# Cross-attention moved into the attention steps of the next batch

## The chip, the core and the metric

The program runs on one core of one Trainium2 chip. The time is the device time of one execution in microseconds; the number for a kernel is the median of its runs. The engines are called TensorE (PE in the profile; PEld is its weight load), VectorE (DVE), ScalarE (ACT), GpSimd (POOL) and SyncE (SP, which only issues DMAs here).

## The reference

A post-norm decoder layer in float32 over 4 batches of 512 rows by 1024 columns:

```python
x = layernorm(x + attn(x))                 # 32 heads, causal, low-rank queries and keys, out @ w_out
x = layernorm(x + xattn(x, ctx, ctx, mask))
x = layernorm(x + ffn(x))                  # int8-valued weights, bf16 activations

def xattn(q, k, v, mask):                  # 32 heads of 32, 8 key-value groups, 64 context rows
    scores = einsum('bsgrd,btgd->bgrst', q, k) / sqrt(32) + mask
    return einsum('bgrst,btgd->bsgrd', softmax(scores), v)
```

The mask is 512 x 64 and the same for every batch and head. Products are float32: each operand is split into a high part (fp32r) and a low part, and a product is the sum of three matmuls (`PASSES`).

## The kernel before

It has four blocks with a barrier after each: the projections of batch 0; the attention of all batches; cross-attention; the feed-forward network.

The attention block is a loop over `STEPS`, written out at build time. There are 128 heads to do (4 batches by 32 heads); step n turns the probabilities of head n and multiplies them by the values, computes the scores of head n+1, the queries of head n+2, and the output product of head n-2, which VectorE adds to `y` in SBUF. In this text b = n // 32 is the batch and l = n % 32 the step within it. Every engine runs its own list of these steps in order. The order of TensorE in a step is: `turn_probs` (three PSUM banks tA, tB, tC), `queries` (bank q, and in even steps a bank rope), `scores` (three banks of their own), pieces of the projections of the next batch in some steps (pj, pk), `outputs` (four banks o0 to o3) and `values` (av).

All but the scores use a ring of five PSUM banks. `ring_uses(n)` lists the uses in TensorE's order, and use number k has bank k % 5. `claim(name)` makes TensorE wait until the use five places earlier has been read out ("drained") by the engine that reads it last. So the place of a use in the list decides for whom TensorE waits. ScalarE's step: copies the high parts of tA to tC and q, then the four exponentials of the softmax of head n+1 (with `rotate`, four copies out of rope, between the second and the third in even steps), then `normalise`, then the rest. VectorE's step: the low parts, the four maxima of the softmax, the reciprocal of the sums, which waits for all four exponentials, then the low parts of projected pieces, then four times `add_out`, then the low part of av. GpSimd does the rotation of the queries in even steps (`r_turn`, `r_sum`) and the low parts of the projection inputs (`px`: 2048 columns, `pw`: 1024 columns).

At l = 3 SyncE stores `y` of the batch before to HBM (`y_dram`) and loads the next batch's x in its place.

The cross-attention block (lines 957 to 1257) is a software pipeline over the 16 row tiles of 128 rows, all engines in step: load `y`, statistics (`stats`), normalise (`x1`), turn, 24 score matmuls, copy out with the scale (ScalarE), add the mask (GpSimd), maximum (VectorE), subtract it (GpSimd), exponential (ScalarE), turn 16 blocks, split, values, turn back, divide by the sums (`outputs`), add to x1 (GpSimd), statistics, normalise, store to `x2_dram`. The weights of the feed-forward block are loaded meanwhile. `kb` and `vb` hold keys and values of one batch, laid out so that one matmul does the four heads of a group.

Of the kernel before, what the change touches and what calls it, by code (L numbers as in the profile page):

```python
# [12 lines left out]
ALU = mybir.AluOpType  # L13
# [44 lines left out]
RING0, RING = 3, 5  # L58


def ring_uses(n):
# [23 lines left out]
USE = {name: k for k, name in enumerate(u for n in range(-3, N + 2) for u in ring_uses(n))}  # L85
# [10 lines left out]
def decoder_program(nc, x, xT, wdn, wdm, wqp, wqr, wvp, rope_tab, ident_in, cmask_in, ctx_in, ctxT, mask4, wg_in, wu_in, wd_in,  # L96
                    inv_g, inv_u, inv_i, s_g, s_u, s_d, out):
    y_dram = nc.dram_tensor("y_dram", (NB, P, DM), F32, kind="Internal").ap()
    y_tiles = y_dram.rearrange("(a b) p d -> a p b d", a=BATCHES)
# [20 lines left out]
    with ctx:  # L120
# [42 lines left out]
        pw_at = place["at"]  # L163
        pw_raw = [sb(f"pw_raw{k}", [P, KX, P], F32) for k in range(2)]
        pw = [[sb(f"pw_hi{k}", [P, KX, P], F32R), sb(f"pw_lo{k}", [P, KX, P], F32R, at=pw_at + 4 * KX * P * k)] for k in range(2)]
        k_full = sb("k_full", [P, HS], F32)
        k_sum = sb("k_sum", [P, HS], F32, at=place["at"] - 4 * HS)
        k_turn = sb("k_turn", [P, HS], F32)

        assert kvf_end <= place["at"], (kvf_end, place["at"])  # L170
# [4 lines left out]
        kc_at = SBUF_END - 4 * (BATCHES * GROUPS * CTX + BATCHES * (GROUPS // 2) * VCOL)  # L175
        assert px_at <= kc_at
        kc_raw = sb("kc_raw", [P, BATCHES, GROUPS, CTX], F32, at=kc_at)
        vb_raw = sb("vb_raw", [P, BATCHES, GROUPS // 2, VCOL], F32, at=kc_at + 4 * BATCHES * GROUPS * CTX)
        ffn_raw_at = kc_at - 3 * 4 * KX * FF
# [4 lines left out]
        vb_zero, kv_raw = sem("vb_zero"), sem("kv_raw")  # L184
# [15 lines left out]
        s_store = sem("s_store")  # L200
# [4 lines left out]
            "nk_full", "nk_cos", "nk_turn", "nk_sin", "nk_sum", "nk_hi", "nk_lo"))  # L205

# [95 lines left out]
        STEPS = range(-3, N + 2)  # L302
# [4 lines left out]
        with nc.Block() as block:  # L307
            @block.sync
            def _(sp):
# [43 lines left out]
                def step(n):  # L353
# [26 lines left out]
                    if 0 <= n and b + 1 < BATCHES:  # L380
                        c = b + 1
                        if l == 1:
                            sp.dma_start(px_raw[:], xT[c][:, :, 0:HS]).then_inc(px_ld, 16)
                            load_piece(c, 0)
                            load_piece(c, 1)
                        for (sh, mm), s in PIECE_STEP.items():
                            if s == l:
# [4 lines left out]
                                if k == OUTS - 1:  # L392
                                    sp.dma_start(px_raw[:], xT[c][:, :, HS:SEQ]).then_inc(px_ld, 16)
                    if 0 < b and l == 3 and n < N + 2:

                        for i in range(SB):
                            drained_of(("o", HEADS * b - 1, i))
                            drained_of(("o", HEADS * b - 2, i))
                        sp.dma_start(y_tiles[b - 1], y[:, (b - 1) % 2]).then_inc(s_store, 16)
                        if b + 1 < BATCHES:  # L400
                            sp.wait_ge(s_store, 16 * b)
                            sp.dma_start(y[:, (b + 1) % 2], x[b + 1]).then_inc(s_y[(b + 1) % 2], 16)
                    if n == HEADS * (BATCHES - 1) + 4:
                        sp.wait_ge(vb_zero, 3)
                        for c in range(BATCHES):
                            for r in range(REP):
                                sp.dma_start(kc_raw[XD * r:XD * r + XD, c],
                                             ctxT[c].rearrange("(g d) t -> d g t", d=XD)).then_inc(kv_raw, 16)
                            for k in range(2):
                                sp.dma_start(vb_raw[CTX * k:CTX * k + CTX, c, :, XD * k:XD * k + XD],  # L410
                                             ctx_in[c].rearrange("t (q k d) -> k t q d", k=2, d=XD)[k]).then_inc(kv_raw, 16)
                for n in STEPS:
                    step(n)
                for i in range(SB):
                    drained_of(("o", N - 1, i))
                    drained_of(("o", N - 2, i))
                sp.dma_start(y_tiles[BATCHES - 1], y[:, (BATCHES - 1) % 2]).then_inc(s_store, 16)

            @block.tensor
            def _(pe):  # L420
# [135 lines left out]

                def step(n):
# [11 lines left out]
                    if 0 <= n and b + 1 < BATCHES:  # L569
# [3 lines left out]
                        for sh, s in TURN_STEP.items():  # L573
                            if s == l:
                                turn_latents(b + 1, sh)
                    if 2 <= n < N + 2:
                        outputs(n)
# [6 lines left out]
            def _(act):  # L584
# [86 lines left out]
                def next_batch(c, l):  # L671

                    for sh in range(2):
                        if l == (6, 18)[sh]:
# [4 lines left out]
                    for (sh, m), s in PIECE_STEP.items():  # L679
                        k = OUTS * sh + M_ORDER.index(m)  # L680
                        if l == s - 2:
# [4 lines left out]
                            nc.scalar.copy(pw[k % 2][0][:], pw_raw[k % 2][:]).then_inc(pw_hi_done, 1)  # L686

                def step(n):
# [4 lines left out]
                    if 0 <= m < N:  # L693
                        nc.scalar.copy(qlat[0][:, m % 2, :], full(("q", m))).then_inc(q_hi, 1)
                    softmax_exp(n + 1, lambda: rotate(m // 2) if 0 <= m < N and m % 2 == 0 else None)
                    absorbed_high(n)
                    if 0 <= n + 1 < N:
                        normalise(n + 1)
                    if 0 <= m < N and m % 2 == 0:
# [25 lines left out]
            def _(dve):  # L725
# [78 lines left out]

                def step(n):
# [19 lines left out]
                    if late:  # L825
# [3 lines left out]
                        for sh, s in TURN_STEP.items():  # L829
                            if s == l:  # L830
                                latents_low(b + 1, sh)
                    for i in range(SB):
# [7 lines left out]
                    if 0 <= n < N:  # L840
                        name = ("av", n)
                        dve.wait_ge(av_hi, n + 1)
                        lo(outT[1][:, n // 2 % 2, n % 2, :], ring_ap(name), outT[0][:, n // 2 % 2, n % 2, :], drained[bank_of(name)])
                for n in STEPS:
# [3 lines left out]
            def _(pool):  # L848
                def step(n):
# [9 lines left out]
                    if 0 <= n and b + 1 < BATCHES:  # L859
# [13 lines left out]
                        for sh in range(2):  # L873
                            if l == (6, 18)[sh]:
                                pool.wait_ge(px_hi_done, 2 * b + sh + 1)
                                nc.gpsimd.tensor_tensor(px[1][:], px_raw[:], px[0][:].bitcast(F32), ALU.subtract).then_inc(px_split, 1)
                        for (sh, mm), s in PIECE_STEP.items():
                            k = OUTS * sh + M_ORDER.index(mm)
                            if l == s - 2:
# [7 lines left out]
                    if n == HEADS * (BATCHES - 1) + 2:  # L887
                        nc.gpsimd.memset(vb_raw[:], 0.0).then_inc(vb_zero, 1)
                        pool.wait_ge(vb_zero, 1)
                        for k in range(2):  # L890
                            nc.gpsimd.memset(vb_raw[CTX * k:CTX * k + CTX, :, :, 2 * XD + k:2 * XD + k + 1], 1.0).then_inc(vb_zero, 1)
                        pool.wait_ge(vb_zero, 3)
                for n in STEPS:
                    step(n)

        place["at"] = tail_base
        kb = [sb(f"kb{i}", [P, GROUPS, XCOL], F32R) for i in range(2)]
        vb = sb("vb", [P, 2, GROUPS // 2, VCOL], F32R)
        yin = sb("yin", [P, 2, DM], F32)
        mk = sb("mk", [P, 4, CTX], F32)  # L900
        x1 = sb("x1", [P, 4, DM], F32)
# [668 lines left out]
```

## Time and profile before

| | |
|---|---|
| runs | 2766.3, 2768.56, 2770.86 us; median 2768.56 |
| the profiled execution | 2771.35 us, its span 2769.6 us |
| granted TensorE clock, mean | 0.955 |
| busy share of the span | PE 91%, PEld 78%, DVE 67%, ACT 53%, POOL 24% |

The page gives 40 slices of the span, of some 69 us each, and each digit is a tenth:

```profile
PE   7899999999999999999999999999997566657887
DVE  3566666666666656666566666666665799968887
POOL 0122112101111121002112101001000566556654
PEclk8999999999999999999999999999999777778999
```

The first slice holds the projections of batch 0; from there to slice 31 runs attention, then cross-attention to about slice 36, then the feed-forward network. A granted clock of 1.0 means 2.4 GHz and 0.5 means 1.2 GHz; a value between is a mean over the two. In the rows below, "[x <-E]" at the end of a line is the idle time of that engine before it and what ended it.

### The profile page before, as it was taken

Reading aid. Unit: us, or ns where it says so; the run is one execution under the profiler, and the core shown is the slowest. Engines: PE = TensorE matmul, PEld = TensorE weight load, DVE = VectorE, ACT = ScalarE, POOL = GpSimd, SP = SyncE. Lnnn points to the kernel's source line nnn. Section 1 sums busy time; section 2 is a strip of 40 time slices with the busy share of each in tenths; the row PEclk is TensorE's granted clock in tenths of the full one; section 3 lists DMA queues with packets and bytes.
Section 4 is the critical chain, followed back from the end, with each engine's and each line's share of the span. In section 5 each row is a group of like instructions: output and inputs, shape, how many; then the busy total and the mean of one; then the engine's idle time right before and its main releaser. Section 6 shows DMA issues by size and latency. Waiting matters only on the chain. (4 is left out here: it accounts for less than half of the span.)

```text
span 2769.6 us, 37975 instructions
## 1 busy us (share of the span) xinstructions
PE 2522.7 (91%) x13656; PEld 2156.6 (78%) x13656; DVE 1844.6 (67%) x3489; ACT 1456.9 (53%) x3196; POOL 661.8 (24%) x388
## 2 busy tenths in 40 slices
PE   7899999999999999999999999999997566657887
PEld 5788888888888888888888888888886454535775
DVE  3566666666666656666566666666665799968887
ACT  3566566556555565556555556556553454543221
POOL 0122112101111121002112101001000566556654
PEclk8999999999999999999999999999999777778999
DMA  5345454444533432353333335433333221112232
GB/s 197 133 151 166 162 172 144 144 135 170 177 111 111 141 122 96 117 191 125 117 120 128 105 101 156 126 107 111 117 111 115 112 87 55 46 58 79 100 106 76
DMA packets 172095, 339.08 MB, mean 122 GB/s; under 512 B 22544, under 2 KB 80144, under 8 KB 168976
## 3 DMA queue, kind: packets, MB, share of 16 engines
q1 hardware_dynamic: 171920, 336.78, 36.2%
q8 instruction: 106, 1.74, 0.3%
q14 instruction: 69, 0.57, 0.1%
HBM read 259.13 MB, written 77.59 MB: 122 GB/s over the span
## 5 line engine op out<-in xcount | busy, mean ns | idle before, releaser
L539 PE MATMUL ps<-wvo,outT 128*128 128x512 f32 x3072 | 735.8, 395 | 6.1 <-DVE cq L783 4.5
L539 PEld LDWEIGHTS ps<-wvo,outT 128*128 128x128 f32 x3072 | 568.4, 188 | 132.5 <-issue 11.8
L617 ACT ACTIVATE prob<-ps,nmax 128x512 f32<-128x512 f32 (+3 forms) x512 | 267.7, 525 | 396.7 <-DVE nmax L759 392.5
L856 POOL TENSOR_TENSOR r_turn<-r_turn,sin 128x512 f32<-128x512 f32 x64 | 82.7, 1292 | 1367.7 <-ACT r_turn L602 1367.7
L803 DVE TENSOR_TENSOR y<-ps,y 128x512 f32<-128x512 f32 x512 | 329.4, 680 | 91.3 <-PE ps L539 90.2
L453 PE MATMUL ps<-cq,wabs 128*128 128x512 f32 x1152 | 299.9, 405 | 4.8 <-DVE wabs L731 4.8
L624 ACT ACTIVATE prob<-prob,rinv 128x512 f32<-128x512 f32 (+3 forms) x512 | 246.1, 552 | 55.6 <-DVE rinv L824 55.6
L553 PEld LDWEIGHTS ps<-pT,kv 128*128 128x128 f32 x1536 | 247.2, 188 | 32.0 <-ACT k_turn L655 4.9
L759 DVE TENSOR_REDUCE nmax<-ps 128x1 f32<-128x512 f32 (+3 forms) x512 | 251.6, 491 | 17.4
L553 PE MATMUL ps<-pT,kv 128*128 128x512 f32 (+3 forms) x1536 | 260.4, 319 | 2.4 <-ACT k_turn L655 2.4
L453 PEld LDWEIGHTS ps<-cq,wabs 128*128 128x128 f32 x1152 | 209.5, 191 | 44.2 <-DVE wabs L731 5.2
L731 DVE TENSOR_TENSOR pT<-ps,pT 128x512 fp32r<-128x512 f32 (+1 forms) x384 | 206.3, 592 | 6.8 <-ACT pT L591 6.8
L718 ACT CAST outT<-ps 128x512 fp32r<-128x512 f32 x128 | 74.9, 585 | 245.3 <-PE ps L553 245.1
L731 DVE TENSOR_TENSOR outT<-ps,outT 128x512 fp32r<-128x512 f32 x128 | 88.5, 691 | 139.5 <-ACT outT L718 137.9
L437 PE MATMUL ps<-ident,prob 128*128 128x128 f32 x1280 | 166.1, 277 | 11.2 <-ACT prob L624 11.2
L755 DVE TENSOR_TENSOR ps<-ps,cmask 128x128 f32<-128x128 f32 x512 | 150.0, 293 | 39.2 <-PE ps L486 35.9
L591 ACT CAST pT<-ps 128x512 fp32r<-128x512 f32 (+1 forms) x384 | 173.8, 533 | 1.1 <-PE ps L437 1.1
L483 PE MATMUL ps<-kvT,qlat 128*128 128x512 f32 (+3 forms) x512 | 165.4, 323 | 0.0
L485 PE MATMUL ps<-kr,q_rope 128*128 128x512 f32 (+3 forms) x512 | 165.2, 323 | 0.0
L484 PE MATMUL ps<-kvT,qlat 128*128 128x512 f32 (+3 forms) x512 | 164.7, 322 | 0.0
L486 PE MATMUL ps<-kr,q_rope 128*128 128x512 f32 (+3 forms) x512 | 164.2, 321 | 0.0
L482 PE MATMUL ps<-kvT,qlat 128*128 128x512 f32 (+3 forms) x512 | 158.1, 309 | 1.2 <-DVE q_rope L731 1.2
(178 smaller groups left out, 4649.6 us busy)
## 6 DMA issues: line engine op xcount, KB each, us to landing
wvo<-keep_o SPq DMA_DIRECT2D x192, 512.0 KB, 5.0
wabs<-keep_q SPq DMA_DIRECT2D x288, 192.0 KB, 2.5
keep_o<-wvo SPq DMA_DIRECT2D x64, 512.0 KB, 4.4
wv_raw<-wvp SPq DMA_DIRECT2D x16, 1152.0 KB, 7.0
keep_q<-wabs SPq DMA_DIRECT2D x96, 192.0 KB, 2.4
pw_raw<-wdm SPq DMA_DIRECT2D x30, 512.0 KB, 3.9
wq_raw<-wqp SPq DMA_DIRECT2D x32, 256.0 KB, 2.6
y<-x SPq DMA_DIRECT2D x4, 2048.0 KB, 11.2
```

What stands on the lines that cost most here:

```text
L437: last = nc.tensor.transpose(dst[:, c:c + P], prob[:, PCOL[i] + P * j:PCOL[i] + P * j + P], ident[:])
L453: last = nc.tensor.matmul(dst, wabs[wi][:, h, k, :], cq[xi][:, b % 2, k, :], start=(k == 0 and c == 0), stop=(k == KQ - 1 and c == 2))
L483: nc.tensor.matmul(dst, qlat[0][:, h, rows], kvT[1][:, u, keys], start=False, stop=False)
L485: nc.tensor.matmul(dst, q_rope[:, h, rows], kr[0][:, u, keys], start=False, stop=False)
L539: last = nc.tensor.matmul(dst, outT[oi][:, p % 2, hh, P * i:P * i + P], wvo[wi][:, hh, SEQ * g:SEQ * g + SEQ], start=(hh == 0 and c == 0), ...
L553: last = nc.tensor.matmul(dst[:, P * j:SEQ], kv[ki][:, u, j, :], pT[pi][:, TCOL[j]:TCOL[j] + TLEN[j]], start=(j == 0 and c == 0), stop=(j ...
L591: nc.scalar.copy(pT[0][:, c:c + w], full((part, n))[:, 0:w]).then_inc(pT_hi, 1)
L617: nc.scalar.activation(prob[:, PCOL[i]:PCOL[i] + P * (i + 1)], ps[:, bk, c0:c0 + P * (i + 1)], ACT.Exp, bias=nmax[:, i:i + 1], accum_out=r ...
L624: nc.scalar.activation(prob[:, c:c + w], prob[:, c:c + w], ACT.Copy, scale=rinv[:, i:i + 1]).then_inc(norm_done, 1)
L731: nc.vector.tensor_tensor(dst, src, hi.bitcast(F32), ALU.subtract).then_inc(done, 1)
L759: nc.vector.tensor_reduce(nmax[:, i:i + 1], ps[:, bk, c0:c0 + w], AX, ALU.max, negate=True).then_inc(neg_max, 1)
L803: nc.vector.tensor_tensor(dst, full(name), dst, ALU.add).then_inc(drained[bank_of(name)], 1)
```

## The change

The cross-attention block is gone. The cross-attention of batch c is cut into eight units: unit u takes row tile u % 4 and half u // 4 of the groups (four groups, sixteen heads). A unit has five stages, one per step, that begin at step `UNIT_STEP[u]` = 3, 4, 6, 7, 9, 10, 12, 13 of batch c+1: turn its half of x1 (xT, 4 transposes, one bank), scores (xs, 12 matmuls, two banks), turn the probabilities (xp, 8 transposes, two banks), values (xv, 6 matmuls, two banks), turn back (xo, 8 transposes, two banks). They take their banks from the same ring of five, between `scores` and `outputs` of the step, in the order xo, xv, xs, xT, xp. So a step of l = 3 to 17 has stages of one to four units.

The units of the last batch run in 22 more steps after the last head (`STEPS` ends at N + X_END + 1).

Other engines: ScalarE copies `avT`, the high parts of xp and xT after `normalise` (`cross_out`), and does the exponential of a unit and the two normalisations (now an activation with bias and scale, in place in `y`) early in a step (`cross_early`). VectorE does, after the reciprocal of the step and before `add_out`, first `cross_products` (xo: reciprocal and product into `av`, one buffer of 256 columns; low parts of xT and xp), then `cross_logits` (scale and mask in one instruction per bank out of PSUM, and the maximum); the statistics and the low part of the keys come at the end of the step (`cross_late`). GpSimd adds `av` to `y`, subtracts the maximum, and does the roots. `lg`, the logits, has one buffer of 1024 columns. `y` stays in SBUF: it is normalised and summed in place and goes straight to `x2_dram`.

The pieces of the next batch's projections come in steps 18 to 22 and 25 to 29, one a step (before: 8 to 28, one in two steps), with their inputs split one step ahead (before: two), `px` at steps 17 and 24. The weights of the feed-forward block are loaded in the extra steps. The cut diff:

```diff
-PIECE_STEP = {(sh, m): (8, 20)[sh] + 2 * k for sh in range(2) for k, m in enumerate(M_ORDER)}
+PIECE_STEP = {(sh, m): (18, 25)[sh] + k for sh in range(2) for k, m in enumerate(M_ORDER)}
+PX_LOAD, PX_SPLIT = (15, 22), (17, 24)
+UNITS = 2 * SB
+UNIT_STEP = [3 + 3 * u // 2 for u in range(UNITS)]
+X_STAGES = ("xT", "xs", "xp", "xv", "xo")
+X_ORDER = ("xo", "xv", "xs", "xT", "xp")
+X_END = UNIT_STEP[-1] + 8
+KEY_STEP = (2, UNIT_STEP[SB])
...
+    if b >= 1:
+        for stage, u in units_in(l):
+            out += [(stage, b - 1, u)] if stage == "xT" else [(stage, b - 1, u, k) for k in range(2)]
     if 2 <= n < N + 2:
         out += [("o", n - 2, i) for i in range(SB)]
...
-        STEPS = range(-3, N + 2)
+        STEPS = range(-3, N + X_END + 1)
...
+                    if n == N + 3:
+                        filled_by(("o", N - 1, SB - 1))
+                        for i, w_in in enumerate((wg_in, wu_in, wd_in)):
+                            sp.dma_start(w3_raw[i][:], w_in).then_inc(w3_ld, 16)
...
             @block.scalar
...
+                    if b >= 1:
+                        cross_early(b - 1, l)
                     softmax_exp(n + 1, lambda: rotate(m // 2) if 0 <= m < N and m % 2 == 0 else None)
                     absorbed_high(n)
+                    if b >= 1 and l <= UNIT_STEP[0]:
+                        cross_out(b - 1, l)
                     if 0 <= n + 1 < N:
                         normalise(n + 1)
+                    if b >= 1 and l > UNIT_STEP[0]:
+                        cross_out(b - 1, l)
...
             @block.vector
...
+                def cross_products(c, l):
+                    for stage, u in units_in(l):
+                        if stage == "xo":
+                            for k in range(2):
+                                name = ("xo", c, u, k)
+                                t = 2 * (UNITS * c + u) + k
+                                o = full(name)[:, 0:REP * VCOL].rearrange("p (r c) -> p r c", c=VCOL)
+                                if t:
+                                    dve.wait_ge(xres, t)
+                                nc.vector.reciprocal(rs[:].rearrange("p (r k) -> p r k", k=2), o[:, :, 2 * XD:VCOL]).then_inc(xinv, 1)
...
+                def cross_logits(c, l):
+                    u = unit_at(l, 1)
...
+                        for k in range(2):
+                            name = ("xs", c, u, k)
+                            nc.vector.scalar_tensor_tensor(
+                                out=lg[:, SEQ * k:SEQ * k + SEQ].rearrange("p (h t) -> p h t", t=CTX),
+                                in0=full(name).rearrange("p (h t) -> p h t", t=CTX), scalar=1.0 / XD ** 0.5,
+                                in1=mk[:, u % SB, :].unsqueeze(1).broadcast_to([P, 2 * REP, CTX]),
+                                op0=ALU.mult, op1=ALU.add).then_inc(drained[bank_of(name)], 1)
...
                                 latents_low(b + 1, sh)
+                    if b >= 1:
+                        cross_products(b - 1, l)
+                        cross_logits(b - 1, l)
                     for i in range(SB):
                         if 2 <= n < N + 2:
                             add_out(n - 2, i)
...
             @block.gpsimd
...
+                    u = unit_at(l, 4)
+                    if u is not None:
+                        i, t = u % SB, 2 * (UNITS * c + u)
+                        for k in range(2):
+                            settled(("xo", c, u, k))
+                            c0 = SEQ * (u // SB) + HS * k
+                            nc.gpsimd.tensor_tensor(y[:, c % 2, i, c0:c0 + HS], y[:, c % 2, i, c0:c0 + HS], av[:],
+                                                    ALU.add).then_inc(xres, 1)
...
-        with nc.Block() as block:
-            @block.sync
-            def _(sp):
-                def step(r, s, ts):
-                    t = 4 * r + s
-                    if ts == 4:
-                        sp.wait_ge(s_store, 16 * BATCHES)
...
-                iterations(pool, step, 6, 2)
```

## Rows read from the trace of the kernel before

**Rows 1.** Stretches: us, busy time per engine (instructions), granted clock, DMA share, GB/s.
```profile
1204.00:1708.00 504.00, 501.48 (x2789) 440.41 (x2788) 312.98 (x637) 291.68 (x681) 80.86 (x53) 1.00 0.38 124
1708.00:2130.54 422.54, 420.21 (x2261) 367.09 (x2259) 269.69 (x549) 230.73 (x550) 33.80 (x26) 1.00 0.36 116
2130.54:2488.96 358.42, 205.03 (x1216) 164.34 (x1216) 295.43 (x453) 163.89 (x260) 203.16 (x99) 0.74 0.21 77
```

**Rows 2.** Timeline, both ends of cross-attention: start, duration, engine, line, operation.
```profile
2129.85 0.69 DVE L803 TENSOR_TENSOR y<-ps,y 128x512 f32<-128x512 f32 x1 [0.67 <-PE ps L539]
...
2488.98 3.60 ACT L1385 CAST w_hi<-w_raw 128x4096 fp32r<-128x4096 f32 x1 [10.68 <-PEq L957]
```

**Rows 3.** Timeline of the attention block, an even step of the last batch.
```profile
1896.26 0.39 PE L482 MATMUL ps<-kvT,qlat 128*128 128x512 f32 x1
...
1899.38 5.68 PE L539 MATMUL ps<-wvo,outT 128*128 128x512 f32 x24
...
1900.15 2.36 ACT L602 COPY r_turn<-ps 32x512 f32<-32x512 f32 x4
...
1903.48 0.18 DVE L824 RECIPROCAL rinv<-rsum 128x4 f32<-128x4 f32 x1 [2.60 <-ACT prob L617]
...
1903.69 1.93 ACT L624 ACTIVATE prob<-prob,rinv 128x512 f32<-128x512 f32 x4 [0.24 <-DVE rinv L824]
1904.02 1.30 POOL L858 TENSOR_TENSOR r_sum<-r_sum,r_turn 128x512 f32<-128x512 f32 x1
```

**Rows 4.** Timeline, the odd step before it.
```profile
1880.54 0.39 PE L482 MATMUL ps<-kvT,qlat 128*128 128x512 f32 x1
...
1886.13 0.18 DVE L824 RECIPROCAL rinv<-rsum 128x4 f32<-128x4 f32 x1 [0.98 <-ACT prob L617]
```

**Rows 5.** Groups by line in cross-attention (2131 to 2480): count | busy us, mean ns.
```profile
L1242 POOL TENSOR_TENSOR lg<-lg,mx 128x2048 f32<-128x2048 f32 x16 | 64.4, 4023 | 0.0
...
L1125 DVE TENSOR_TENSOR xpT<-ps,xpT 128x512 fp32r<-128x512 f32 x64 | 41.6, 682 | 9.1 <-ACT xpT L1091 8.8
L1255 POOL TENSOR_TENSOR x2r<-x,av 128x512 f32<-128x512 f32 x32 | 41.2, 1289 | 51.7 <-DVE av L1150 51.7
...
L1193 DVE TENSOR_REDUCE mx<-lg 128x32 f32<-128x2048 f32 x16 | 36.4, 2275 | 4.3 <-POOL lg L1237 4.3
L1091 ACT CAST xpT<-ps 128x512 fp32r<-128x512 f32 x64 | 36.0, 587 | 59.1 <-PE ps L992 58.3
...
L1110 ACT ACTIVATE lg<-lg 128x2048 f32<-128x2048 f32 x16 | 30.6, 1912 | 5.3 <-POOL lg L1242 5.2
...
L1150 DVE TENSOR_TENSOR av<-ps,rs 128x256 f32<-128x256 f32 x64 | 27.2, 425 | 2.4 <-DVE rs L1147 0.2
...
L1135 DVE BATCH_NORM_STATS2 st<-x2r 128x6 f32<-128x512 f32 x30 | 19.2, 680 | 0.0
...
L1147 DVE RECIPROCAL rs<-ps 128x8 f32<-128x8 f32 x64 | 12.8, 199 | 4.8 <-PE ps L1006 4.8
```

**Rows 6.** Timeline of PEld in cross-attention, the scores at the full clock.
```profile
2419.93 1.56 PEld L1014 LDWEIGHTS ps<-kb,x1T 128*128 128x128 f32 x12
```

**Rows 7.** Timeline of PEld early in attention, after two idle times.
```profile
88.55 2.00 PEld L437 LDWEIGHTS ps<-ident,prob 128*128 128x128 f32 x10 [4.53 <-ACT prob L624]
90.53 2.56 PEld L453 LDWEIGHTS ps<-cq,wabs 128*128 128x128 f32 x9
...
103.17 1.07 PEld L437 LDWEIGHTS ps<-ident,prob 128*128 128x128 f32 x10 [2.39 <-ACT prob L624]
104.22 1.92 PEld L453 LDWEIGHTS ps<-cq,wabs 128*128 128x128 f32 x9
```

**Rows 8.** Groups by line of POOL in batch 2's attention.
```profile
L881 POOL TENSOR_TENSOR pw_lo<-pw_raw,pw_hi 128x1024 fp32r<-128x1024 f32 x10 | 24.0, 2401 | 19.6 <-ACT pw_hi L686 19.6
...
L876 POOL TENSOR_TENSOR px_lo<-px_raw,px_hi 128x2048 fp32r<-128x2048 f32 x2 | 9.2, 4622 | 7.4 <-ACT px_hi L677 7.4
```

**Rows 9.** DMA issues: count, KB each, median us to landing.
```profile
x_dram<-x2o SPq DMA_DIRECT2D x16, 512.0 KB, 2.7
```

More of the change, by code:

```diff
@@ L82, in ring_uses @@
     return out
[L85 removed]
+USE = {name: k for k, name in enumerate(u for n in range(-3, N + X_END + 1) for u in ring_uses(n))}
 def bank_of(name):
@@ L412, in _ @@
                 for n in STEPS:
                     step(n)
[L414 to L417, printed above, removed]
+                sp.wait_ge(x2_st, 16 * NB)
+                sp.wait_ge(w3_ld, 48)
+                sp.wait_ge(bc_ld, 80)
             @block.tensor
@@ new lines, in turn_cross_probs, with cross_values @@
+                def turn_cross_probs(c, u):
+                    pe.wait_ge(xexp, UNITS * c + u + 1)
+                    for k in range(2):
+                        dst = claim(("xp", c, u, k))
+                        for r in range(REP):
+                            c0 = SEQ * k + P * r
+                            last = nc.tensor.transpose(dst[:, P * r:P * r + P], lg[:, c0:c0 + P], ident[:])
+                        last.then_inc(filled, 1)
+                def cross_values(c, u):
+                    pe.wait_ge(vb_lo, c + 1)
+                    for k in range(2):
+                        settled(("xp", c, u, k))
+                        dst = claim(("xv", c, u, k))
+                        for q, (pi, vi) in enumerate(PASSES):
+                            last = nc.tensor.matmul(dst[:VCOL, :], vb[vi][:, 2 * (u // SB) + k, :], xpT[k][pi][:],
+                                                    start=(q == 0), stop=(q == 2))
+                        last.then_inc(filled, 1)
@@ L557, in step, with turn_cross_values @@
+                def turn_cross_values(c, u):
+                    for k in range(2):
+                        settled(("xv", c, u, k))
+                        dst = claim(("xo", c, u, k))
+                        for r in range(REP):
+                            last = nc.tensor.transpose(dst[:, VCOL * r:VCOL * r + VCOL], avT[:, k, P * r:P * r + P],
+                                                       ident[:VCOL, :VCOL])
+                        last.then_inc(filled, 1)
                 def step(n):
@@ new lines, in cross_out @@
+                def cross_out(c, l):
+                    for stage, u in units_in(l):
+                        if stage == "xv":
+                            for k in range(2):
+                                name = ("xv", c, u, k)
+                                nc.scalar.copy(avT[:, k, :], full(name)[:VCOL, :]).then_inc(drained[bank_of(name)], 1)
+                        elif stage == "xp":
+                            for k in range(2):
+                                nc.scalar.copy(xpT[k][0][:], full(("xp", c, u, k)).rearrange("p (r s) -> p r s", r=REP)).then_inc(xp_hi, 1)
+                        elif stage == "xT":
+                            nc.scalar.copy(x1T[0][:], full(("xT", c, u)).rearrange("p (k s) -> p k s", k=SB)).then_inc(xT_hi, 1)
@@ new lines, in cross_keys_high @@
+                def cross_keys_high(c, hf):
+                    if hf:
+                        act.wait_ge(filled, USE["xs", c, SB - 1, 1] + 1)
+                    else:
+                        act.wait_ge(kc_ld, 16 * REP * (c + 1))
+                        act.wait_ge(kb_zero, 2 * c + 2)
+                    for h in range(REP):
+                        rows = slice(XD * h, XD * h + XD)
+                        last = nc.scalar.copy(kb[0][rows, :, CTX * h:CTX * h + CTX], kc_raw[rows, SB * hf:SB * hf + SB])
+                    last.then_inc(kb_hi, 1)
@@ L893, in _ @@
                 for n in STEPS:
                     step(n)
[L896 to L901, printed above, removed]
-        x1T = [sb(f"x1T{i}", [P, KX, P], F32R) for i in range(2)]
-        assert place["at"] <= y_at
-        place["at"] = y_at
-        xpT = [sb(f"xpT{i}", [P, XHEADS // 2, P], F32R) for i in range(2)]
```

590 lines of the change are left out of this document (249 added, 341 removed).

## The prediction, made before the change was built

> **What bounds the kernel now.** I read the busy time of each engine by stage first, then the timeline of single steps, then the groups by line. In attention TensorE is the bound: in batch 2 it is busy 501.5 of 504 us at a granted clock of 1.00, while VectorE has 313 and ScalarE 292 [rows 1]. The last batch, which projects nothing, takes 422.5 us for what is left of it, TensorE again without a gap. Cross-attention is another matter: 358.4 us from the end of the last `add_out` (2130.54) to the first instruction of the feed-forward block (2488.98), with TensorE busy 205, VectorE 295, GpSimd 203 and the clock at 0.74 on average [rows 1, 2]. No engine is full there: the engines wait for one another. So the change takes matmuls out of a stretch that waits and puts them into one where TensorE has nothing to spare; what it gains hangs on how much of the 358 us becomes TensorE time, how much becomes waiting in attention, and how much stays at the end.
>
> **What goes.** The whole block, 358.4 us. The store and reload of `y` go with it; they lay inside the block or beside attention and are worth nothing more.
>
> **What TensorE gets in attention.** At the full clock a turn of 128 columns is 1.07/10 = 0.107 us and a matmul of 512 columns 1.92/9 = 0.213 us [rows 7]; twelve score matmuls are 1.56 us [rows 6]. A unit is then 0.43 (xT) + 1.56 (xs) + 0.86 (xp) + 1.28 (xv) + 0.86 (xo, priced as full turns) = 5.0 us. Twenty-four units lie in batches 1 to 3: 120 us, all on the path, since TensorE is what these batches wait for. It can be a little less (xo turns blocks of 66 columns), hardly more: 108 to 122.
>
> **What waits for what in a step.** This is the term that decides. I count from the first score matmul of a step. In an even step `outputs` start 3.1 us later (1896.26 to 1899.38), the four copies of rope end at 6.25, the reciprocal of the softmax starts at 7.2, `normalise` ends at 9.4, and GpSimd is done with the rotation at 9.1 [rows 3]. In an odd step the reciprocal starts at 5.6 and `normalise` ends 2.2 later, at 7.8 [rows 4]. Before, this chain lay behind `outputs` and `values`. In the new order VectorE reads xo, xT, xp and xs only behind the reciprocal, and ScalarE copies xv, xT and xp only behind `normalise`; but the banks of `outputs` now stand at most five places behind these uses in the ring, so TensorE must wait for them in the middle of its step. A copy out on ScalarE is 0.59 us, a low part or a logits bank on VectorE 0.68, the reciprocal and product of an xo bank 0.20 + 0.43, the sum into `y` on GpSimd 1.29/2 = 0.65 [rows 5]; I allow about 0.1 us for each hand-over, an estimate.
>
> Step 12 (even; xv, xT, xp): TensorE is through with xv, xT and the first xp at 5.3, waits for rope until 6.3, and stands at 6.75 before o0, whose bank is that of the first xv. ScalarE ends `normalise` at 9.4 and that copy at 9.95. Waits: 1.0 + 3.2 = 4.2 us.
>
> Step 8 (even; xo, xs, xp): TensorE is at 5.5 after xs. The first xp needs rope's bank (6.25); the second needs the first xo, read by 7.2 + 0.2 + 0.63 = 8.1; o0 needs the second xo, for which VectorE needs `av` back from GpSimd: 9.1 + 0.65, then 0.63 more, 10.5; o1 needs the first xs, which VectorE reads behind two low parts of xp: 10.5 + 1.36 + 0.68 = 12.6. Waits: 0.7 + 1.5 + 2.0 + 0.7 = 4.9 us.
>
> Step 13 (odd; xo, xv, xs, xT): xs waits for the first xo (6.5), xT for the second (8.05); all later banks are read in time. Waits: 1.3 us.
>
> The same working gives for the steps 3 to 16: 4.1, 3.7, 3.5, 4.4, 2.8, 4.9, 2.6, 3.8, 2.6, 4.2, 1.3, 4.9, 3.3, 2.7. In steps 4 and 5 it is the first xs bank that holds up `outputs` (read behind the low parts of xT or xp), in 6, 9, 12 and 15 the first xv bank, in 7, 8, 10, 11, 14 and 16 the xo banks. Steps 3, 7 and 15 carry a late VectorE as well: the statistics at the end of the step before (two of 0.68 us and four small ones, some 1.9 us) push the maxima back by about 1.5 us in an odd step; ahead of step 3 the key copies of step 2 do so too. The sum is 48.7 us a batch, 146 us in three. Bounds: nothing at all, if every bank is read in time (not below that, since TensorE had only 2.5 us of idle to lose in a batch); 14 steps at the longest wait, 4.9, or 69 us a batch, 206 in all. I take the worked sum, because each of its hand-overs has its row.
>
> **Two more waits.** In step 17 GpSimd's split of `px` (4.62 us) and `pw` (2.40) [rows 8] stands in its list before the sum into `y` of the last unit. It can begin only when ScalarE's `px` copies, behind `normalise`, are done: about 7.8 + 4 x 0.59 = 10.2, so the sum comes at 17.2; VectorE stands at the second xo until 18.0, with `add_out` and everything else queued behind it, and TensorE, which needs that bank for `values`, waits from 9.3 to 18.7: 9.4 us. That is in batches 1 and 2 only, as batch 3 projects nothing: 19 us. In step 24 the `px` split starts at 13.1 and the `pw` split ends at 20.1, where the piece of step 25 could start at 16.6: 3.5 us, in three batches 11 us. Bounds for both: 0 to 40. The projections one a step cost no more: their matmuls are the same, and a load has a whole step to land.
>
> **The tail.** The last batch's units run alone, one chain through a single `lg`. For one unit: two logits banks 1.36, maximum 2.28/2 = 1.14, subtraction 4.02/2 = 2.0, exponential 1.91/2 = 0.96, eight turns, copy 0.59, low part 0.68. At 1.2 GHz the turns are 8 x 0.2 = 1.6 [rows 5, 7]; with hand-overs 9.0 us. Two units make a round; between rounds lie values at the low clock (6 x 0.43), scores (2 x 1.56), xT with its two copies and hand-overs, 8 us. A round is 26 us. Entry: low part of the keys, statistics, root, normalise, turn, scores, 15 us to the first logits. Then three rounds, 80 with the first slowed by the statistics, then two units, 18, then 15 for values, turning back, sums, statistics, normalising and the store, which lands in 2.7 us [rows 9]. Together 128 us. I take the low clock since TensorE had 57% of the time in work in the old block and still stood at 0.74 [rows 1], and here has less. At 2.4 GHz a round is 4.4 us shorter and the tail 108; a hand-over of 0.2 more in each place makes 140. The feed-forward weights load under it, as before.
>
> **The sum**, on the profiled execution's 2771.4 us (span 2769.6): - 358.4 + 120 + 146 + 19 + 11 + 128 = 2837; that execution is 2.8 us above the median of the runs, so I predict 2834 us. The waits in attention are 176 us; the change breaks even where they come to 358.4 - 120 - 128 = 110.
>
> **Rivals.** *The ring turns in time (faster).* VectorE and ScalarE are free for over a third of a batch, and the pieces of projections, which also stand between scores and `outputs`, leave TensorE idle for only 2.5 us a batch. If the evictions come earlier than I lay them, through a softmax chain that is done sooner or a queue that lets TensorE run ahead, the waits shrink. It decides below 110 us in all, 37 a batch; at half of my waits the time is 2746, with none 2658. Against it: a piece takes one bank, so it is read by `normalise` plus one copy before its bank is needed again nine uses later; the stages take five to seven banks. Chance 0.22.
>
> *The clock falls in the waits (slower still).* After an idle time of 4.53 us ten turns took 2.00 us and the nine matmuls behind them 2.56; after 2.39 us they took 1.07 and 1.92 [rows 7]. So one fall costs 0.9 + 0.6 = 1.6 us, and it lies somewhere between these two idle times. My waits of a single piece in steps 4, 5, 6, 12 and 15 are 3.2 to 3.7 us, and others join up; with five to eight falls a batch this adds 24 to 38 us: 2858 to 2872. Against it: the feed-forward block, with TensorE in and out of work, holds the clock. Chance 0.25. The Trainium skill ("TensorE: Matmul & The Clock Gate", section "HAM oscillation — how this bites in real kernels") says that a TensorE that waits between bursts of matmuls is set to its lower clock and pays for it at each burst; the long idle time above agrees, the short one does not.
>
> *It does not hide what it moves.* If each step of 3 to 16 waits as long as the longest, because late work of one step is passed to the next, the waits are 206 and the time 2894. For it: VectorE gets some 4 us more in a step and runs late at each step's end; against it, every step starts its count anew at the scores. Chance 0.1.
>
> **How the numbers follow.** The likeliest, 0.43, is the worked sum, 2800 to 2860 with the bounds of its own terms. Differences under 0.2% (5.5 us) a measurement here cannot tell from none. Faster needs the first rival below its point: 0.21; the time falls within 0.2% of before only near that point: 0.05; slower takes the rest: 0.74. The range is 2735 to 2890: it takes in the upper half of the first rival and the two slower ones nearly whole.
>
> **What would show it.** The trace after must show TensorE idle before L539-type matmuls (`outputs`) in steps 3 to 16 with VectorE's xo, xs or ScalarE's avT as releaser, some 45 to 50 us a batch; one idle time of about 9 us in step 17 of batches 1 and 2; batches of some 600 us where they were 504; and 115 to 130 us between the last head and the feed-forward block. The prediction is wrong if TensorE stays over 95% busy in batches 1 to 3, or if the tail is under 90 us.

## The result, and the profile after

The changed kernel takes 2872.2 us (median of 4 runs, 2867.84 to 2874.83), the kernel before 2768.27 us (4 runs, 2766.3 to 2770.86). The ratio is 1.0373, with a 95% interval of 1.0355 to 1.0391: slower, as forecast, and 38 us above the 2834 predicted. The profiled execution of after has a span of 2869.5 us, 99.9 us more than before, and a mean granted clock of 0.947 (before 0.955).

The page of after, part 1: busy time, share of the span, instructions. TensorE's share fell by only one point, in a longer span.

```profile
PE 2575.7 (90%) x13656; PEld 2180.2 (76%) x13656; DVE 1790.2 (62%) x3581; ACT 1456.6 (51%) x3196; POOL 598.8 (21%) x471
```

Stretches of after, columns as in [rows 1]: batches 1, 2 and 3, the tail (the last batch's units alone), the feed-forward block.

```profile
647.00:1267.00 620.00, 567.72 (x3104) 489.57 (x3103) 373.80 (x774) 332.81 (x748) 114.49 (x97) 0.96 0.33 105
1267.00:1884.00 617.00, 564.71 (x3087) 487.52 (x3086) 372.67 (x772) 331.54 (x745) 114.48 (x96) 0.96 0.33 105
1884.00:2460.20 576.20, 534.63 (x2855) 458.47 (x2854) 365.28 (x756) 304.14 (x691) 77.33 (x82) 0.96 0.30 95
2460.20:2587.50 127.30, 66.92 (x304) 49.02 (x304) 61.75 (x137) 40.93 (x60) 32.46 (x40) 0.65 0.20 81
2587.50:2869.50 282.00, 227.81 (x1088) 181.41 (x1088) 232.02 (x386) 81.44 (x116) 159.38 (x82) 0.92 0.26 92
```

Where batch 2 had TensorE busy for 501.5 of 504 us at a clock of 1.00 [rows 1], it is now busy 565 of 617 at 0.96: it waits, and some of its work runs at the lower clock. To measure a step I take the start of its first turn of probabilities (L437 before, L513 after) and that of the next step. By these starts batches 1, 2 and 3 are 113.9, 113.8 and 101.0 us longer, batch 0 is 4.4 longer and begins 3.5 earlier; the tail is 127.3, the old block of 358.4 is gone, the feed-forward block is 1.4 longer. That sums to 99.9.

The cleanest comparison is batch 3, which projects nothing, from its first turn to that of its last step, 31 steps, in three kernels: before, after, and the best one of the experiments (late stages, early sums, q_rope first, early split).

```profile
1655.84:2108.46 452.62, 452.62 (x2453) 396.61 (x2453) 293.20 (x602) 259.11 (x616) 40.16 (x33) 1.00 0.37 117
```
```profile
1884.47:2438.11 553.64, 514.39 (x2757) 441.69 (x2757) 354.18 (x738) 299.69 (x681) 76.57 (x81) 0.96 0.30 94
```
```profile
1767.69:2270.79 503.10, 493.63 (x2758) 428.98 (x2757) 350.63 (x738) 302.68 (x681) 77.15 (x81) 1.00 0.32 104
```

After and the best kernel issue the same matmuls in this stretch. At a clock of 1.00 they take 493.63, so the cross-attention work itself is 493.63 - 452.62 = 41.0 us a batch. In the changed kernel the same instructions take 514.39, 20.8 more, because the clock falls; and TensorE is idle for 553.64 - 514.39 = 39.3. The three make the 101.0.

The waits are where the steps were worked out to have them. PEld in steps 4 and 5 of batch 3 (start, duration, line, operation, count, [idle before <- what ended it]; the last line is step 6):

```profile
1959.12 2.61 PEld L615 LDWEIGHTS ps<-wvo,outT 128*128 128x128 f32 x12
1965.38 3.61 PEld L615 LDWEIGHTS ps<-wvo,outT 128*128 128x128 f32 x12 [3.65 <-DVE lg L1043]
...
1985.07 6.57 PEld L615 LDWEIGHTS ps<-wvo,outT 128*128 128x128 f32 x18 [3.56 <-DVE lg L1043]
...
2008.93 7.98 PEld L615 LDWEIGHTS ps<-wvo,outT 128*128 128x128 f32 x24 [3.21 <-issue]
```

`outputs` (L615) stop for the banks of xs, which VectorE reads at L1043, and in step 6 for that of xv (its line names no releaser; in TensorE's list below it is among the waits for `avT`). Twelve outputs take 2.61 us ahead of the wait of step 4 and 3.61 behind it. TensorE's waits over the whole span (total, times, longest), those of the new stages:

```profile
PE ps L615 <- ACT avT L846: 30.4, 12, 3.0
...
PE ps L615 <- DVE lg L1043: 20.6, 9, 3.2
...
PE ps L629 <- DVE av L1018: 17.7, 2, 8.8
PE ps L615 <- DVE av L1018: 15.3, 12, 1.8
...
PE ps L658 <- ACT r_turn L737: 11.1, 12, 1.1
PE ps L638 <- DVE av L1018: 9.8, 10, 1.6
```

The two of 8.8 us are step 17 of batches 1 and 2. The timeline of batch 1 there shows the order that makes them: GpSimd's two splits stand ahead of its sum into `y`, VectorE waits 11.12 us for `av`, and TensorE waits for VectorE.

```profile
1013.30 4.49 POOL L1210 TENSOR_TENSOR px_lo<-px_raw,px_hi 128x2048 fp32r<-128x2048 f32 x1 [16.99 <-ACT px_hi L812]
1017.75 2.34 POOL L1215 TENSOR_TENSOR pw_lo<-pw_raw,pw_hi 128x1024 fp32r<-128x1024 f32 x1
1020.05 0.72 POOL L1169 TENSOR_TENSOR y<-y,av 128x256 f32<-128x256 f32 x1
1020.88 0.21 DVE L1016 RECIPROCAL rs<-ps 128x8 f32<-128x8 f32 x1 [11.12 <-POOL y L1169]
...
1021.60 1.65 PE L629 MATMUL ps<-pT,kv 128*128 128x512 f32 x3 [8.85 <-DVE av L1018]
```

### The profile page after: what moved, and what is told of

Read it like the earlier page. It is cut to its first block and busy times, and to the rows that moved or that the text cites. A ratio compares the mean times of both kernels' runs of the same rounds, so it can differ in the third digit from the quotient of the medians.

```text
span 2869.5 us, 37987 instructions
## 1 busy us (share of the span) xinstructions
PE 2575.7 (90%) x13656; PEld 2180.2 (76%) x13656; DVE 1790.2 (62%) x3581; ACT 1456.6 (51%) x3196; POOL 598.8 (21%) x471
## 5 line engine op out<-in xcount | busy, mean ns | idle before, releaser
L615 PE MATMUL ps<-wvo,outT 128*128 128x512 f32 x3072 | 790.1, 414 | 73.8 <-ACT avT L846 30.4
L615 PEld LDWEIGHTS ps<-wvo,outT 128*128 128x128 f32 x3072 | 601.3, 199 | 225.9 <-issue 59.2
L993 DVE TENSOR_TENSOR y<-ps,y 128x512 f32<-128x512 f32 x512 | 334.4, 683 | 129.1 <-PE ps L615 127.3
L529 PE MATMUL ps<-cq,wabs 128*128 128x512 f32 x1152 | 302.2, 407 | 4.8 <-DVE wabs L921 4.8
L529 PEld LDWEIGHTS ps<-cq,wabs 128*128 128x128 f32 x1152 | 210.5, 192 | 45.1 <-DVE wabs L921 5.2
L513 PE MATMUL ps<-ident,prob 128*128 128x128 f32 x1280 | 165.7, 277 | 11.3 <-ACT prob L759 11.3
```

Of the source, the lines that this page charges most:

```text
L513: last = nc.tensor.transpose(dst[:, c:c + P], prob[:, PCOL[i] + P * j:PCOL[i] + P * j + P], ident[:])
L529: last = nc.tensor.matmul(dst, wabs[wi][:, h, k, :], cq[xi][:, b % 2, k, :], start=(k == 0 and c == 0), stop=(k == KQ - 1 and c == 2))
L615: last = nc.tensor.matmul(dst, outT[oi][:, p % 2, hh, P * i:P * i + P], wvo[wi][:, hh, SEQ * g:SEQ * g + SEQ], start=(hh == 0 and c == 0), ...
L993: nc.vector.tensor_tensor(dst, full(name), dst, ALU.add).then_inc(drained[bank_of(name)], 1)
```

## The experiments

The table gives by how many us a step of batch 3 is longer than in the kernel before. "Worked" is the working of the prediction: its price of the step's stages on TensorE at the full clock plus its waits. The columns are named for the edits below. The diffs are cut; angle brackets stand for lines of the kernel.

| step | worked | after | late stages | copies first | busy waits | all four |
|---|---|---|---|---|---|---|
| 4 | 5.7 | 7.1 | 1.9 | 3.3 | 5.4 | 1.9 |
| 5 | 5.9 | 8.4 | 5.1 | 3.6 | 5.8 | 3.6 |
| 6 | 7.0 | 9.5 | 2.8 | 4.7 | 6.9 | 2.8 |
| 8 | 8.2 | 9.7 | 3.5 | 10.0 | 9.8 | 5.7 |
| 9 | 5.2 | 6.8 | 4.6 | 3.1 | 6.9 | 2.8 |
| 12 | 6.8 | 8.5 | 2.8 | 4.7 | 8.5 | 2.8 |
| 13 | 5.4 | 5.4 | 3.8 | 5.4 | 5.4 | 3.8 |
| 14 | 8.2 | 9.4 | 3.5 | 9.4 | 9.4 | 5.6 |
| all 31 | 88.7 | 101.0 | 50.9 | 79.4 | 94.2 | 50.5 |

**Late stages.** On the ring and on the lists of TensorE and VectorE the cross stages go behind the outputs of the step; ScalarE's list stays. The ring has the same five banks.

```diff
 # ring_uses, and the same in TensorE's step
-    if b >= 1: <cross stages>
     if 2 <= n < N + 2: <outputs>
+    if b >= 1: <cross stages>
 # VectorE's step
-                    if b >= 1: cross_products(b - 1, l); cross_logits(b - 1, l)
                     for i in range(SB): add_out(n - 2, i)
+                    if b >= 1: cross_products(b - 1, l); cross_logits(b - 1, l)
```

> Edit: the five stages of a unit take their ring banks behind the four banks of outputs instead of ahead of them; TensorE does outputs first, VectorE add_out first. Same instructions, same counts. Theory (TensorE waits in the middle of its step because the banks of outputs stand behind banks that are read only after the softmax): outputs then claim banks read early, the waits of steps 3 to 16 shrink from about 49 to under 10 us a batch, and the clock falls that follow them (about 11 us a batch) go too: 2872 - 3 x 50 = about 2720 us. Rival (VectorE and ScalarE have not enough time in these steps for the added work, wherever it stands): the steps stay as long, 2850 to 2880 us. Rival (the late VectorE work now delays the next step's softmax instead): half of the gain comes back, about 2800 us.

Measured: 2718.37 us (2717.03 to 2720.61), ratio 0.9816 (0.9799 to 0.9832). The waits in front of `outputs` that the new stages made are gone; the largest one left inside attention, that of the scores for `q_rope`, was 1.5 us in the changed kernel. TensorE's waits of this kernel inside attention:

```profile
PE ps L558 <- DVE q_rope L921: 22.1, 16, 2.0
...
PE ps L529 <- DVE av L1018: 12.0, 2, 6.0
```

So 154 us lay in the order of the bank uses, with the two lists that follow it, and not in the work. Ring and lists were not tried apart. With the same stages in the same steps, batch 3 is 50.9 us longer than before instead of 101.0, and 41.0 of that is the work. The wait of step 17 did not vanish. It moved: the queries of step 18 (L529) wait 6.0 us for the same `av`, twice.

**Early sums.** GpSimd adds `av` to `y` ahead of the splits.

```diff
+                    if b >= 1: cross_sums(b - 1, l)      # y += av
                     <px split, pw split>
                     if b >= 1: cross(b, l)               # without the sums
```

> Edit: GpSimd adds av to y before its px and pw splits of the step, not behind them. Theory (in step 17 of batches 1 and 2 the second xo waits for a sum that stands behind two splits): step 17 loses its extra 10.5 us in batches 1 and 2, all else stays: 2872 - 21 = 2851 us. Rival (the wait has another source, such as the px load): no change, 2872 us. Rival (the splits, now later, delay the first projection in step 18): 2860 to 2872 us.

Measured: 2852.16 us (2847.35 to 2855.03), ratio 1.0292 (1.0274 to 1.0309), 20.0 us less. Step 17 of batch 1, 11.06 us longer in the changed kernel, is now 0.54 longer. The wait was GpSimd's order.

**Copies first.** ScalarE copies the cross stages out ahead of `normalise` in every step, not behind it.

```diff
-                    if b >= 1 and l <= UNIT_STEP[0]:
+                    if b >= 1:
                         cross_out(b - 1, l)
                     if 0 <= n + 1 < N:
                         normalise(n + 1)
-                    if b >= 1 and l > UNIT_STEP[0]:
-                        cross_out(b - 1, l)
```

> Edit: ScalarE does its copies of xv, xT and xp before normalise in every step, not only in step 3; the ring stays. Theory (the first banks of outputs wait for these copies, which stand behind normalise): in steps 4, 5, 6, 9, 12 and 15 the waits of 3.2 to 3.7 us shrink by the 2 us that normalise takes and stay below the length at which the clock falls: 2 us of wait and 1 to 2 us of clock in six steps, about 20 us a batch, 2812 us. Rival (VectorE's order alone holds the banks): no change, 2872 us. Rival (normalise, now later, delays the next step's turns): 2872 us or more.

Measured: 2808.01 us (2806.82 to 2808.64), ratio 1.0137 (1.0120 to 1.0154). The steps whose wait was put down to an xv bank, or to an xs bank read behind the low parts of xT and xp, lose 3.7 to 4.8 us (4, 5, 6, 9, 12 in the table; step 15, of the same kind, loses 2.0); the steps put down to xo (8, 13, 14) keep theirs. In the list of waits those of `outputs` for `avT` fall from 30.4 us to 5.6, and those for `lg` from 20.6 to 6.1.

**Late stages and early sums.** Both edits together.

> Edit: both, stages behind outputs and sums before the splits. Theory: the two gains add, about 2720 - 20 = 2700 us, faster than before by 2.5%. Rival (they overlap, since with the stages behind outputs step 17 has slack): 2720 us, as the first edit alone.

Measured: 2711.11 us (2706.93 to 2713.01), ratio 0.9782 (0.9766 to 0.9799). Early sums are worth 20 us alone and 7 here. With late stages the wait of step 17 stood in step 18, which was 11 to 12 us longer than before; it is now 7 to 8 longer, against 3.6 in the changed kernel, since `values` wait there for the next in line (ScalarE's copies into `k_turn`, a part of the next batch's projections, up to 2.8 us). The expectation counted on more.

**Busy waits.** This one is for the clock. In each of the steps 4, 5 and 6 TensorE repeats the last turns ahead of `outputs`, 16 turns more that change nothing.

```diff
 # turn_rows
-                    for k in range(SB):
+                    for k in list(range(SB)) * (5 if u == 1 else 1):
 # turn_cross_probs
-                        for r in range(REP):
+                        for r in list(range(REP)) * (5 if u < 2 and k == 1 else 1):
```

> The changed kernel (2872.2 us), except that TensorE does useless work where it would wait: in steps 4, 5 and 6 of each batch the last turn ahead of the outputs (xT of unit 1, the second xp of units 0 and 1) is written five times over, 16 turns of 128 columns more, 1.7 us at the full clock. What it waits for in those steps (a bank that VectorE or ScalarE frees) does not depend on these turns. Theory (the clock falls in waits of 3.2 to 3.7 us): the idle times shrink to some 1.5 to 1.9 us and the clock stays up; steps 4, 5 and 6 lose the 1.4 + 2.5 + 2.5 us by which they were longer than work and waits explain, 6.4 a batch, 19 in three: 2853 us (2848 to 2860), with a granted clock of 1.00 in steps 5 and 6. Rival one (the excess is more waiting, the clock has no part): the end of the wait is set elsewhere, so 2872 us, within 4. Rival two (the work is not hidden): 9 x 1.7 = 15 us more, 2887.

Measured: 2856.18 us (2855.68 to 2858.55), ratio 1.0316 (1.0299 to 1.0333): 16 us less for more work. PEld of this kernel in steps 4 and 5 (columns as above): the same wait, for the same bank, is shorter by the added turns, and the twelve outputs behind it take 2.62 us, not 3.61.

```profile
1947.14 2.21 PEld L638 LDWEIGHTS ps<-ident,y 128*128 128x128 f32 x20
...
1953.82 2.62 PEld L615 LDWEIGHTS ps<-wvo,outT 128*128 128x128 f32 x12 [1.91 <-DVE lg L1043]
...
1971.93 3.95 PEld L615 LDWEIGHTS ps<-wvo,outT 128*128 128x128 f32 x18 [1.81 <-DVE lg L1043]
```

Steps 4, 5, 6, 7 and 8 of batch 3 (columns as in [rows 1], the granted clock third from the end), first in the changed kernel, then in this one. Steps 7 and 8 have no added turns.

```profile
1948.91:1971.69 22.78, 19.56 (x103) 16.63 (x102) 15.11 (x31) 11.87 (x25) 5.21 (x5) 0.93 0.25 81
1971.69:1993.78 22.09, 18.95 (x97) 16.19 (x97) 12.53 (x24) 8.72 (x20) 1.91 (x1) 0.85 0.20 66
1993.78:2019.03 25.25, 21.49 (x104) 17.73 (x104) 13.89 (x30) 14.74 (x30) 3.27 (x4) 0.86 0.23 74
2019.03:2038.60 19.57, 17.85 (x107) 15.31 (x107) 14.59 (x33) 9.49 (x21) 4.11 (x5) 1.00 0.24 74
2038.60:2063.97 25.37, 21.55 (x114) 18.16 (x114) 15.10 (x30) 12.07 (x26) 5.86 (x5) 0.87 0.23 73
```
```profile
1937.39:1958.55 21.16, 19.67 (x118) 17.27 (x118) 14.26 (x30) 11.87 (x25) 5.22 (x5) 1.00 0.26 88
1958.55:1978.00 19.45, 18.06 (x113) 16.02 (x113) 13.17 (x25) 8.72 (x20) 1.91 (x1) 1.00 0.24 75
1978.00:2000.58 22.58, 20.57 (x120) 17.57 (x120) 13.70 (x30) 14.74 (x30) 3.28 (x4) 1.00 0.27 82
2000.58:2020.13 19.55, 17.83 (x108) 15.31 (x107) 14.59 (x33) 9.49 (x21) 4.11 (x5) 1.00 0.23 74
2020.13:2045.60 25.47, 21.51 (x115) 18.20 (x114) 15.10 (x30) 12.06 (x26) 5.86 (x5) 0.87 0.21 73
```

The three steps go to a clock of 1.00 and lose 1.62, 2.64 and 2.67 us, 6.9 together; what is left of them is the worked length, within 0.3 us. Steps 7 and 8 stay as they were.

Step 4 alone would be weak evidence, since the same wait does not always end in the same clock. Early sums does not touch this step. There a wait as long as that of the changed kernel left the step at a clock of 0.86 in batch 1 and at 1.00 in batch 3 (the wait in PEld's timeline, then the step, of each batch):

```profile
732.42 4.76 PEld L615 LDWEIGHTS ps<-wvo,outT 128*128 128x128 f32 x12 [3.65 <-DVE lg L1043]
716.01:739.93 23.92, 20.69 (x103) 17.53 (x102) 15.15 (x31) 11.86 (x25) 5.20 (x5) 0.86 0.25 78
...
1948.49 2.63 PEld L615 LDWEIGHTS ps<-wvo,outT 128*128 128x128 f32 x12 [3.63 <-DVE lg L1043]
1932.10:1953.24 21.14, 17.93 (x103) 15.49 (x102) 14.29 (x30) 11.86 (x25) 5.20 (x5) 1.00 0.28 88
```

Steps 4 to 7 together are 30.9 us longer than before in every batch of the changed kernel, 29.5 to 32.0 in those of early sums and 23.9 to 24.0 with the added turns: the effect of the turns is clear of this spread. Batches 1 to 3 are 6.8 us shorter each, 20 in all. The medians differ by less, since the repeats also lie in the tail, in the chain: batch 3 and the tail together are 1.5 us shorter, so the tail is some 5.3 longer.

**q_rope first.** On top of late stages and early sums, VectorE makes the low half of `q_rope` ahead of the cross stages, and ScalarE its high half ahead of the cross copies.

```diff
 # VectorE's step, behind add_out
+                    <wait rot_hi; lo(q_rope ...) twice>
                     if b >= 1: cross_products(b - 1, l); cross_logits(b - 1, l)
-                    <wait rot_hi; lo(q_rope ...) twice>
 # ScalarE's step, behind normalise
+                    <wait rot_sum; copy q_rope twice>
                     if b >= 1 and l > UNIT_STEP[0]: cross_out(b - 1, l)
```

> The kernel with late stages and early sums (2711.1 us), and with the low half of the turned queries (q_rope) ahead of the cross stages on VectorE, its high half ahead of the cross copies on ScalarE. Theory: the 22 us in which the scores waited for q_rope (16 times) go, and nothing stands in for them: 2689 us (2685 to 2695). Rival: the wait moves: ScalarE's copies of xv, xT and xp and VectorE's xo, xs now stand behind GpSimd's rotation, which ends at about 9 us of an even step, so the next stage or the next step's turns wait by as much: 2705 to 2715.

Measured: 2708.4 us (2706.61 to 2709.69), ratio 0.9780 (0.9764 to 0.9796). The forecast of 2689 was wrong and its rival right: the scores' waits for `q_rope` fall from 22.4 us to 1.0, but steps 8, 10 and 14 of batch 3, 3.5, 3.9 and 3.5 us longer than before without this edit, are 6.5, 6.1 and 5.7 longer with it; this eats up most of what the odd steps gain (5 and 11 are 3.1 and 3.8 us shorter). TensorE's waits of this kernel show what they wait for, the `av` products that now stand behind GpSimd's rotation:

```profile
PE ps L658 <- DVE av L1018: 8.1, 6, 1.4
...
PE ps L629 <- DVE av L1018: 5.5, 6, 0.9
```

**Early split.** The changed kernel with the second `px` split one step sooner.

```diff
-    PX_LOAD, PX_SPLIT = (15, 22), (17, 24)
+    PX_LOAD, PX_SPLIT = (15, 22), (17, 23)
```

> The changed kernel (2872.2 us) with the second px split in step 23, where no piece follows, instead of step 24. Theory (the piece of step 25 waits about 4.4 us for GpSimd's two splits in a row): step 25 grows by 2.9 us as the other pieces do, not by 7.3, three times: 13 us less, 2859 us (2855 to 2863). Rival: the split in step 23 must wait for that step's own piece, which still reads px, and holds up ScalarE and GpSimd there by as much: 2868 to 2876.

Measured: 2862.42 us (2857.65 to 2868.27), ratio 1.0331 (1.0314 to 1.0348), 9.8 us less. Step 25 grows by 2.89 us where it grew by 7.3, in batches 1 and 2; in batch 0 it had grown by 3.2 only, so there was less to win than three times 4.4. Step 24 paid 1.6 us for it in batch 0, none in the others, so the steps give 7.5 us in all; the median's 9.8 stands in runs that lie 10.6 us apart.

**All four.** Late stages, early sums, q_rope first, early split.

> Late stages, early sums, q_rope first and the second px split in step 23, together. Theory: the parts add up, 2711 - 22 - 13 = 2676 us (2670 to 2685), 3.3% under the kernel before; a batch then costs little more than the 39 us of TensorE's own work, and the tail of some 127 us is what is left. Rival: with the waits of attention gone, ScalarE and VectorE are what the steps wait for, and only the larger part counts: 2689 us or more.

Measured: 2700.77 us (2699.26 to 2702.92), ratio 0.9755 (0.9738 to 0.9771), 2.45% faster than the kernel before and the best of those run. The expected 2676 was missed by some 19 us that q_rope first did not bring and 5 that the early split did not.

## Why the prediction was right

**The mechanism.** The ring makes TensorE wait in front of `outputs` for stages that VectorE and ScalarE read late in the step. The waits of steps 4 and 5 were worked out at 3.7 and 3.5 us and came at 3.65 and 3.56; that of step 6, put at 3.2 to 3.7 with four others, came at 3.21. That ScalarE's late copies hold up steps 4, 5, 6, 9, 12 and 15 is shown by copies first, and that the order does it by late stages; that the xo steps wait for VectorE is read from the list of waits alone. The first rival (the ring turns in time) is out, and so is the third: idle times in steps 3 to 16 of batch 3 are 1.2 to 3.8 us a step, never 4.9. Of the signs named beforehand one held only in part: 45 to 50 us of waits a batch in front of `outputs` were forecast; batch 3 has 39.3 of idle time in all, and the three lines above for L615 come to some 22 a batch. The rest of the waits stand between the stages (L638, L649, L658).

**TensorE's work.** 5.0 us a unit, 40 a batch: measured 41.0.

**The waits of steps 3 to 16.** This is the term that was mis-sized. Three batches were priced at 146 us, 48.7 each. Measured is batch 3's 101.0 less 41.0 of work; batches 1 and 2, less 41.0 each and less the waits of steps 17 and 25, give 58 each; 176 in all. The 30 us more are what two errors of opposite sign leave over: in batch 3 the 60 us are 39.3 of idle time and 20.8 of slower work, where the sum had 48.7 and nothing.

The waits were priced too long. Steps 7, 11, 13, 15 and 16 of batch 3 stand at a clock of 1.00; TensorE is idle in them for 8.94 us (their lengths less its busy time), where 12.7 were worked out (length, TensorE's busy time, clock, DMA share, GB/s):

```profile
2019.03:2038.60 19.57, 17.85 (x107) 1.00 0.24 74
2109.55:2128.99 19.44, 17.28 (x106) 1.00 0.22 75
2153.17:2172.24 19.07, 17.88 (x108) 1.00 0.24 76
2197.38:2215.37 17.99, 16.23 (x92) 1.00 0.27 82
2215.37:2235.88 20.51, 18.40 (x101) 1.00 0.37 116
```

The clock was left at its upper level. In batch 3 it is below 1.00 in nine of the fourteen steps (3, 4, 5, 6, 8, 9, 10, 12 and 14). Busy waits shows what that costs in steps 4 to 6: their idle time is 10.1 us in the changed kernel and 4.9 with the added turns, which by their price of 0.107 us take 5.1. The waits are as long at either clock, and the 6.9 us that these steps lose are slower work. For the other steps this is read from the clock alone, and how much of their slower work only fills time in which TensorE would have waited is not shown. The reason for leaving the clock out, that the feed-forward block holds it with TensorE in and out of work, was the wrong comparison: nothing shown there said how long its single idle times are.

The second rival's time, 2858 to 2872, is the time that came; the likeliest case's own 2800 to 2860 does not hold it, and I had put the greater chance on that case. The rival was right in its cause, but its sum is in part luck: it charged 24 to 38 us in three batches on top of the full waits, and the slower work is 20.8 us in batch 3 alone, with shorter waits to make up for it.

The Trainium skill ("TensorE: Matmul & The Clock Gate", section "HAM oscillation — how this bites in real kernels") says that a TensorE that waits between bursts falls to the lower clock and pays for it at every burst. The changed kernel's trace agrees: 0.93, 0.85 and 0.86 in the steps with these waits, 1.00 with the waits filled. Early sums does not agree on every burst: one wait of 3.63 us left its step at 1.00.

**Step 17.** Priced 9.4 us in two batches; 10.5 more than in batch 3, 8.85 of it idle. Early sums takes it away, 20 us, as the chain had it.

**Step 25.** Priced 3.5 in three batches, 11 us; measured 4.4 in two and 0.3 in the first, 9; early split takes these back, and 1.3 us in batch 0 are the price.

**The tail.** 128 predicted, 127.3 measured, at a granted clock of 0.65 with TensorE busy for 66.9 us. Its rounds were not tried one by one, so that its terms are right each by itself stays open.

**The break-even.** The waits were to decide at 110 us: with late stages and early sums they are 47 by the same account (three batches 57.4, 58.9 and 53.9 longer, less 41.0 of work each), 63 under that point, and that kernel is 59 us faster than the kernel before beside it. The forecast was a forecast of this order of stages, not of the idea.

## What to carry to other kernels

When work is put into a ring of buffers that an engine claims in order, put each new use behind those uses whose readers come early, and look at who reads a buffer five places on: here the order of uses, on the ring and on two engines' lists, was worth 154 us, with the same banks and the same work. A wait can cost a matmul engine more than its length, since the clock behind it may be lower: 1.6 to 2.7 us a step here, behind waits of 3.2 to 3.65. Look at the granted clock by step before a wait is priced, and check a priced sum term by term, since a right total can hide two wrong terms. Removing one wait pays in full only if the next one in line is shorter: early sums were worth 20 us alone and 7 behind late stages, q_rope first 22 in the list of waits and 3 in the time.

## What the runs showed of the hardware

Useless matmuls made the kernel faster by 16 us, because they kept TensorE's clock up through waits of 3.2 to 3.65 us, which they cut to between 1.5 and 1.9. And a step needs no single long wait: step 8 of the changed kernel has a granted clock of 0.87, while step 7 stands at 1.00, and these are the only idle times of step 8 in PEld's timeline:

```profile
2050.18 0.42 PEld L658 LDWEIGHTS ps<-ident,lg 128*128 128x128 f32 x4 [1.29 <-issue]
2051.84 0.48 PEld L658 LDWEIGHTS ps<-ident,lg 128*128 128x128 f32 x4 [1.24 <-DVE av L1018]
...
2054.40 7.46 PEld L615 LDWEIGHTS ps<-wvo,outT 128*128 128x128 f32 x24 [2.08 <-issue]
```

All three are under the 2.39 us after which the clock was still up in [rows 7], so the prediction's reading, that a fall takes one idle time somewhere between 2.39 and 4.53 us, does not hold. A stretch of several short waits close together was priced as waits alone. Nor does one long wait always lower the clock: in early sums 3.65 us did so in step 4 and 3.63 us did not.
